# The second attention's softmax sums in eight copies a head, and a matrix that spreads their inverses

## The edit

A head's sums now lie in eight copies, 16 heads in 128 partitions, so that 128 columns of bank 6 hold them. VectorE inverts 128 columns, two TensorE matmuls against the 0/1 matrix `head_pick` spread the inverses to 256 columns of bank 7, ScalarE copies the output from bank 6 to SBUF, and VectorE multiplies the two. In a pass, VectorE now adds the projection of tile it-2 instead of it-1, the multiplication of tile it-1 stands behind `masked_scores`, and TensorE's projection stands last. The steps behind (normalisation, gate, choice, ranks, scatters) come one pass later.

```diff
-    SUM_AT = [t1 + 4 if t1 < 12 else t1 + 3 for _, t1 in GROUPS]
+    SUM_AT = [t1 + 5 if t1 < 12 else t1 + 4 for _, t1 in GROUPS]
     RANK_AT = [a + 1 for a in SUM_AT]
...
+        inverse = o_t[:, 0, 0:P]
...
-        head_ones = sb("head_ones", [P, VW1])
+        head_ones = sb("head_ones", [P, DC, VW1])
+        head_pick = sb("head_pick", [P, DC, P])
...
                     for half in range(2):
-                        link(nc.gpsimd.memset(head_ones[half * S2:(half + 1) * S2, half * DH1:(half + 1) * DH1], 1.0))
+                        for c in range(DC):
+                            a = c * DH1 + half * DH1 // 2
+                            link(nc.gpsimd.memset(head_ones[half * S2:(half + 1) * S2, c, a:a + DH1 // 2], 1.0))
+                    for c in range(DC):
+                        pick = head_pick[:, c].rearrange("p (r h d) -> p r h d", h=2, d=DH1)
+                        link(nc.gpsimd.affine_select(out=pick, in_=pick, compare_op=ALU.not_equal, fill=1.0, base=-c * DH1,
+                                                     pattern=[[-VW1, P // VW1], [-DH1 // 2, 2], [0, DH1]],
+                                                     channel_multiplier=1))
...
             def values(t):
                 pe.wait_ge(p1T_ready, t + 1)
                 if t >= 1:
-                    pe.wait_ge(o1_ready, t)
+                    pe.wait_ge(o1_copied, t)
...
+                for c in range(DC):
                     for j in range(c * KP1 // DC, (c + 1) * KP1 // DC):
                         i, r = PAIR_AT.index(j), j % (KP1 // DC) * VW1
-                        last = matmul(PS[6][r:r + VW1, D + c * P:D + (c + 1) * P], head_ones[:], PB[:, t % 2, i * P:(i + 1) * P])
+                        last = matmul(PS[6][r:r + VW1, D:D + P], head_ones[:, c], PB[:, t % 2, i * P:(i + 1) * P],
+                                      start=(c == 0), stop=(c == DC - 1))
                 last.then_inc(pv1, 1)
 
-            def project(t):
-                pe.wait_ge(o1_ready, t + 1)
+            def spread_inverse(t):
+                pe.wait_ge(inverse1, t + 1)
                 if t >= 1:
                     pe.wait_ge(x3_ready, t)
                 for c in range(DC):
+                    last = matmul(PS[7][:, c * P:(c + 1) * P], head_pick[:, c], inverse)
+                last.then_inc(spread1, 1)
+
+            def project(t):
+                pe.wait_ge(o1_ready, t + 1)
+                for c in range(DC):
                     last = matmul(PS[7][:, 0:D], oT[:, t % 2, c], wT[:, 3, c], start=(c == 0), stop=(c == DC - 1))
                 last.then_inc(proj_ps, 1)
...
-                pe.wait_ge(x3_ready, min(SUM_AT[g], NT))
+                pe.wait_ge(o1_ready, min(SUM_AT[g], NT))
+                pe.wait_ge(x3_ready, min(SUM_AT[g] - 1, NT))
...
-                for stage, t in ((attention_scores, it + 1), (probs_transpose, it),
-                                 (queries1, it + 2), (gate_scores, it - 3), (project, it - 1), (x2_transpose, it + 3),
-                                 (x3_transpose, it - 2), (values, it)):
+                for stage, t in ((attention_scores, it + 1), (probs_transpose, it), (spread_inverse, it - 1),
+                                 (queries1, it + 2), (gate_scores, it - 4), (x2_transpose, it + 3),
+                                 (x3_transpose, it - 3), (values, it)):
...
+                if 0 <= it - 1 < NT:
+                    project(it - 1)
...
+            def copy_output(t):
+                act.wait_ge(inverse1, t + 1)
+                if t >= 2:
+                    act.wait_ge(proj_ps, t - 1)
+                nc.scalar.activation(oT[:, t % 2].rearrange("p c n -> p (c n)"), PS[6][:, 0:D], ACT.Copy).then_inc(o1_copied, 1)
...
             for it in range(-1, NT + 6):
+                t = it - 1
+                if 0 <= t < NT:
+
+                    dve.wait_ge(pv1, t + 1)
+                    V.reciprocal(inverse, PS[6][:, D:D + P]).then_inc(inverse1, 1)
+                t = it - 2
+                if 0 <= t < NT:
+
+                    dve.wait_ge(proj_ps, t + 1)
+                    dve.wait_ge(x2b_ready, t + 1)
+                    at["x3", t] = mark(V.scalar_tensor_tensor(X[:, t], PS[7][:, 0:D], vfac[:, 2, t:t + 1], X[:, t],
+                                                              ALU.mult, ALU.add))
                 for g, (t0, t1) in enumerate(GROUPS):
                     if it == RANK_AT[g]:
                         ranks(g)
-                t, u = it - 1, (it - 1) % 2
                 if 0 <= t < NT:
-
-                    dve.wait_ge(pv1, t + 1)
-                    if t >= 2:
-                        dve.wait_ge(proj_ps, t - 1)
-                    out = oT[:, u].rearrange("p c n -> p (c n)")
-                    link(V.reciprocal(out, PS[6][:, D:2 * D]))
-                    V.tensor_tensor(out, PS[6][:, 0:D], out, ALU.mult).then_inc(o1_ready, 1)
+                    wait_step(at["x3", t])
+                    stats(X[:, t], mv[:, 4, t], x3_ready)
...
-                    if it == t1 + 4 == SUM_AT[g]:
+                    if it == t1 + 5 == SUM_AT[g]:
                         sum_choices(g)
-                    if it == t1 + 3:
+                    if it == t1 + 4:
                         choose(g)
...
                 t = it - 1
                 if 0 <= t < NT:
 
-                    dve.wait_ge(proj_ps, t + 1)
-                    dve.wait_ge(x2b_ready, t + 1)
-                    link(V.scalar_tensor_tensor(X[:, t], PS[7][:, 0:D], vfac[:, 2, t:t + 1], X[:, t], ALU.mult, ALU.add))
-                    stats(X[:, t], mv[:, 4, t], x3_ready)
+                    dve.wait_ge(spread1, t + 1)
+                    dve.wait_ge(o1_copied, t + 1)
+                    out = oT[:, t % 2].rearrange("p c n -> p (c n)")
+                    V.tensor_tensor(out, PS[7][:, 0:D], out, ALU.mult).then_inc(o1_ready, 1)
```

More of the change, by code:

```diff
@@ L336, in flamingo_kernel @@
         pv1 = sem("pv1")
+        o1_copied = sem("o1_copied")
+        inverse1 = sem("inverse1")
+        spread1 = sem("spread1")
         o1_ready = sem("o1_ready")
@@ L577, in _ @@
                     nc.gpsimd.memset(V1[:], 0.0)
+                    nc.gpsimd.memset(head_pick[:], 0.0)
                     link(nc.gpsimd.memset(head_ones[:], 0.0))
@@ L941, in x2_transpose @@
                     pe.wait_ge(x2T_ready, t)
-                if t >= 6:
-                    pe.wait_ge(x3T_ready, t - 5)
+                if t >= 7:
+                    pe.wait_ge(x3T_ready, t - 6)
                 for c in range(DC):
@@ L949, in x3_transpose @@
                 pe.wait_ge(xn3_ready, t + 1)
-                pe.wait_ge(x2T_ready, min(t + 5, NT))
+                pe.wait_ge(x2T_ready, min(t + 6, NT))
                 if t >= 1:
@@ L960, in queries1 @@
                     pe.wait_ge(q1_ready, t)
-                if t >= 6:
-                    pe.wait_ge(gate_ready, t - 5)
+                if t >= 7:
+                    pe.wait_ge(gate_ready, t - 6)
                 for ec in range(DC):
@@ L970, in gate_scores @@
                 pe.wait_ge(x3T_ready, t + 1)
-                pe.wait_ge(q1_ready, min(t + 5, NT))
+                pe.wait_ge(q1_ready, min(t + 6, NT))
                 if t >= 1:
@@ L1010, in values @@
                         matmul(PS[6][r:r + VW1, c * P:(c + 1) * P], V1[:, t // TB, j], PB[:, t % 2, i * P:(i + 1) * P])
+                for c in range(DC):
                     for j in range(c * KP1 // DC, (c + 1) * KP1 // DC):
                         i, r = PAIR_AT.index(j), j % (KP1 // DC) * VW1
-                        last = matmul(PS[6][r:r + VW1, D + c * P:D + (c + 1) * P], head_ones[:], PB[:, t % 2, i * P:(i + 1) * P])
+                        last = matmul(PS[6][r:r + VW1, D:D + P], head_ones[:, c], PB[:, t % 2, i * P:(i + 1) * P],
+                                      start=(c == 0), stop=(c == DC - 1))
                 last.then_inc(pv1, 1)
+            def spread_inverse(t):
+                pe.wait_ge(inverse1, t + 1)
+                if t >= 1:
+                    pe.wait_ge(x3_ready, t)
+                for c in range(DC):
+                    last = matmul(PS[7][:, c * P:(c + 1) * P], head_pick[:, c], inverse)
+                last.then_inc(spread1, 1)
             def project(t):
                 pe.wait_ge(o1_ready, t + 1)
-                if t >= 1:
-                    pe.wait_ge(x3_ready, t)
                 for c in range(DC):
@@ L1274, in exponentials @@
                 nc.scalar.activation(EB[:, t % 2], EB[:, t % 2], ACT.Exp).then_inc(exp1, 1)
-            for it in range(-4, NT + 5):
+            def copy_output(t):
[3 more added lines that the diff above has]
+                nc.scalar.activation(oT[:, t % 2].rearrange("p c n -> p (c n)"), PS[6][:, 0:D], ACT.Copy).then_inc(o1_copied, 1)
+            for it in range(-4, NT + 6):
                 for g, (t0, t1) in enumerate(GROUPS):
-                    if it == t1 + 4:
+                    if it == t1 + 5:
                         act.wait_ge(dexp_in, g + 1)
```

(26 more changed lines are left out.)

## What the kernel has to compute

```python
def _L1_xattn_ref(query, key, value, mask, wq, bq, wk, bk, wv, bv, wo, bo):
    B, S, D, H = (2, 512, 256, 16)
    DK = D // H
    ...
    scores = jnp.einsum('bhqd,bhkd->bhqk', q, k) / jnp.sqrt(jnp.float32(DK))
    scores = jnp.where(mask[:, None, :, :] == 0, -jnp.inf, scores)
    p_attn = jax.nn.softmax(scores, axis=-1)
    x = jnp.einsum('bhqk,bhkd->bhqd', p_attn, v)
    x = x.transpose(0, 2, 1, 3).reshape(query.shape[0], -1, H * DK)
    return jnp.einsum('bsd,ed->bse', x, wo) + bo
...
x = x + jnp.tanh(g_xattn[1]) * _L1_xattn_ref(_layernorm(x, axis=-1), ctx_1024, ctx_1024, mask_BxSxS2_ik0, ...)
x = x + jnp.tanh(g_ffn[1]) * _L1_ffn_ref(_layernorm(x, axis=-1), ...)   # 8 experts, the best 2 of each token
```

## The kernel as it stood

| | before |
|---|---|
| median of 3 executions | 579.56 us (577.45 to 581.29) |
| the profiled execution's own time | 580.11 us |
| its span in the profile | 578.0 us |
| mean granted TensorE clock | 0.813 of full speed |
| busy TensorE matmul / VectorE / ScalarE / GpSimd | 446.4 / 441.9 / 347.1 / 335.7 us |
| chain that ended last | VectorE 59%, TensorE 12%, issue 9%, GpSimd 8%, ScalarE 5% |

### Its profile

The page is one execution under the profiler, slowest core; times in us unless marked ns, Lnnn a source line. Parts: engine busy times, 40 slices in busy tenths (PEclk is TensorE's granted clock), DMA queues, the critical chain, the costliest instruction groups (busy, mean ns, idle before and its releaser), DMA issues.

```text
span 578.0 us, 11713 instructions
## 1 busy us (share of the span) xinstructions
PE 446.4 (77%) x3070; PEld 352.2 (61%) x3073; DVE 441.9 (76%) x2041; ACT 347.1 (60%) x927; POOL 335.7 (58%) x574
## 2 busy tenths in 40 slices
PE   3657695787785788679997987629999999999900
PEld 2445474565564333357886866514999999999900
DVE  6999999999993479867999999870356565666626
ACT  3564897676666598715776654221677777777600
POOL 7467767867865143554331455474377777777630
PEclk9985577555565799977999899657999999999965
DMA  9950200100000000009920000001122222222139
GB/s 240 260 113 19 60 20 21 36 19 19 2 1 2 0 1 1 1 16 359 381 93 20 21 20 21 19 12 28 39 69 73 74 75 73 74 66 71 55 121 346
DMA packets 49807, 42.51 MB, mean 74 GB/s; under 512 B 29288, under 2 KB 43280, under 8 KB 49360
## 3 DMA queue, kind: packets, MB, share of 16 engines
q1 hardware_dynamic: 44256, 29.40, 17.3%
q0 software_dynamic: 4768, 10.28, 5.7%
q10 hardware_dynamic: 720, 2.10, 0.9%
HBM read 32.07 MB, written 9.70 MB: 72 GB/s over the span
## 4 chain that ended last, share of the span: by engine, by line
DVE 59%; PE 12%; issue 9%; POOL 8%; ACT 5%; DVEq 3%; DMA 3%; SPq 0%; POOLq 0%; ACTq 0%
PE bank L710 11%; DVE R L1424 7%; DVE EPB L1430 6%; DVE oT L1827 5%; POOL rsx L695 4%; DVE wT L1902 3%; DVE nmax L1707 3%; DVE o_t L1891 3%; DVE st L1915 2%; DVEq L1889 2%; DVE EPB L1710 2%; DVE tmp L1910 2%; DMA WR<-result 2%; POOL rsx L694 2%; DVE EPB L1413 1%
## 5 line engine op out<-in xcount | busy, mean ns | idle before, releaser
L710 PEld LDWEIGHTS bank<-xT,EPB 128*128 128x128 f32 x624 | 75.6, 192 | 3.5 <-issue 1.6
L710 PE MATMUL bank<-xT,EPB 128*128 128x128 f32 x624 | 76.1, 275 | 1.1 <-ACT xT L1358 1.1
L710 PE MATMUL bank<-R,K 128*128 x312 | 73.6, 379 | 0.0
L485 POOL TENSOR_SCALAR rs<-mv 128x1 f32<-128x1 f32 (+1 forms) x68 | 16.3, 239 | 78.4 <-DVE mv L1385 32.7
L710 PEld LDWEIGHTS bank<-R,K 128*128 128x128 f32 x312 | 56.3, 190 | 6.1
L1902 DVE SCALAR_TENSOR_TENSOR wT<-tmp,mvx,R 128x256 f32<-128x256 f32 x39 | 19.7, 504 | 43.5 <-POOL rsx L695 43.5
L1424 DVE MAX8 R<-EPB 128x8 f32<-128x32 f32 x512 | 52.4, 175 | 0.1
L703 POOL DMA_INDIRECT wT<-tokens,tab x39 | 41.4, 1062 | 15.5 <-DMA tab<-slot_table 8.1
L688 POOL DMA_INDIRECT result<-wT,tab x39 | 40.0, 1025 | 12.1 <-issue 10.6
L710 PE MATMUL bank<-K,xT 128*128 128x256 f32 x64 | 31.3, 640 | 20.3 <-ACT xT L1135 20.3
L1355 ACT ACTIVATE EPB<-WR 128x1024 f32 x39 | 42.1, 1078 | 6.3 <-DVE tile_r L1879 6.1
(11 more groups left out here) (270 smaller groups left out, 1280.8 us busy)
## 6 DMA issues: line engine op xcount, KB each, us to landing
WR<-in_fside_Bx8xSxS_dram SPq DMA_DIRECT2D x16, 256.0 KB, 3.2
WR<-in_L_ffn_w_dram SPq DMA_DIRECT2D x2, 2048.0 KB, 12.1
R<-in_L_ffn_w_dram SPq DMA_DIRECT2D x2, 2048.0 KB, 21.4
X<-in_x_dram SPq DMA_DIRECT2D x4, 512.0 KB, 5.5
tokens<-XN SPq DMA_DIRECT2D x16, 128.0 KB
WR<-result SPq DMA_DIRECT2D x3, 512.0 KB, 7.1
WR<-result ACTq DMA_DIRECT2D x3, 512.0 KB, 7.5
out_dram<-X SPq DMA_DIRECT2D x3, 512.0 KB, 6.3
```

The lines of the kernel that those rows point to most:

```text
L710: return nc.tensor.matmul(out, lhsT, rhs, start=start, stop=stop)
```

## On the chip

Run time went up by 1.1%.

| | before | after |
|---|---|---|
| median | 579.30 us (4 executions) | 585.52 us (4 executions, 583.16 to 587.05) |
| ratio after to before | | 1.011, 95% interval 1.0073 to 1.0146 |
| span of the profiled execution | 578.0 us | 583.8 us |

What follows compares the result with a forecast made beforehand. The prediction took VectorE and TensorE to bound the first attention passes and VectorE alone the later ones. About 8 us gained, 8 us given back in the tail and 1 to 2 us of lower clock gave 581 us, range 575 to 587.

Steps and rivals of the forecast that it cites:

- The gain of the passes: Later ten attention passes: 0.5 us each, 5 us in all, plus some 3 us moved out; last reciprocal about 8 us earlier.
- The first six passes: Start of the second attention: no gain expected, since TensorE fills these passes as VectorE does and gets more work.
- the two added matmuls: Two more TensorE matmuls in each attention tile, put at about 0.3 us a tile by matmuls of that shape.
- The tail: From last reciprocal to end of scatters: 33 us instead of 24.6, 8 us more, all 18 scatters behind the last statistics step.
- TensorE's clock: At the experts' start: TensorE, idle longer behind its filler, may begin at a lower clock, costing 1 to 2 us.
- The way to 574 us: Strongest opposite case: later passes give 0.87 us each, first ones 0.4, total about 574 us; faster by over 1% had 0.15.

## Review

### Why the prediction was right, and which terms were too small

The main cause of the slower time is the order of GpSimd's work at the end of the attention. There GpSimd issues scatters, indirect DMAs that fill the experts' slot table, and in the same program order `rstd`, a step of the normalisation of each tile. The change moves every later step one pass on, so that the six scatters of tiles 7 to 9 stand behind the last tile's `rstd`, where 12 others already stood. Putting these six back ahead of it, and nothing else, brought the changed kernel from 585.52 to 577.22 us. Moving them behind it in the kernel before, with its attention as it was, took that from 579.86 to 587.38 us.

The measured 585.52 us lies in the upper part of the range of 575 to 587, and 1.1% over the kernel before. That is the outcome "slower by over 1%", to which the prediction gave 0.25, and not "within 1%", to which it gave 0.6; with an interval from 0.7 to 1.5% the runs hardly separate the two. The mechanism was the predicted one, a gain in the passes that the tail takes back; two terms on the way were too small.

- The gain of the passes. The prediction held that TensorE fills the first six passes as much as VectorE, so that a shorter reciprocal gives nothing there; that later passes give 0.5 us each, 5 us in all; and that 3 us of work leave the loop: 8 us at the last reciprocal. Measured: 6.0 us. The nine later passes gave 8.4 us, in about these two parts: VectorE was busy 11.5 us less in them, of which nine reciprocals are 7.1 and other work 4.3 us, while its idle time grew by 3.0 us. (TensorE's mean granted clock in these passes was 0.90 before and 1.00 after, but VectorE waited only 1.2 us for TensorE in them before, so the clock holds little of the gain.) The attention began 0.5 us later.
- The first six passes. They cost 1.95 us and did not stay equal: the first three took 0.3 us less in all, and each of the next three went from 5.70 to 6.46 us. The prediction saw that TensorE "gets more" there and priced that at nothing; this is the first mis-sized term. It had also read the two added matmuls too cheaply, at 0.3 us: the row that it used has 13.7 us in 104 records, and a float32 matmul of this shape stands in the trace as two records, so two matmuls come to 0.53 us. Of the 0.76 us, these matmuls take 0.45 us from their start to that of the next ones. The rest, by the trace and tested by no run, is a further gap of TensorE of 0.33 us ahead of the scores, which now follow the projection. With the spread in bfloat16, two matmul records in place of four, a pass got 0.28 us back.
- The tail. The prediction counted 33 us from the last reciprocal to the end of the scatters instead of 24.6. The trace shows 32.65 us instead of 24.58, and for the reasons given: GpSimd waits 5.03 us for the last statistics with 18 scatters behind them, each 1.26 us after the one before, and VectorE multiplies for the last projection only behind the choice of a group, from 368.65 us on. A scatter's row lasts 0.96 us, but behind the last one 2.58 us pass from its start until SyncE goes on to load the table. The Trainium skill ("Perfetto Trace Analysis", "DMA Instruction — SWDGE (GPSIMD)") says why a row can be the shorter of the two: the profile's end of such an instruction is the end of writing its descriptors, and not that of moving the data. The 0.96 and 2.58 us agree with that.
- TensorE's clock. The prediction gave 1 to 2 us to a lower clock at the start of the experts, behind a longer idle time. In the profile it was 3.9 us: the filler matmuls, which only keep TensorE busy until the experts, end at 399.59 us, TensorE does nothing until 404.08, and two expert tiles then run at a granted clock of 0.50, 1.2 GHz, in 9.52 us; at 2.4 GHz they took 5.62 before. With 18 more fillers they took 5.64 us at a granted 1.00, and the kernel 582.64 us, 2.9 us less. The Trainium skill ("TensorE: Matmul & The Clock Gate", "Loop structure matters more than you think") states that a matmul behind a long wait for a DMA runs cold, and the trace agrees: the two first tiles at 0.50 behind an idle 4.5 us. This is the second mis-sized term; two other executions lost 2.2 us there.

So the sum of 581 us missed 585.52 by 2 us in the first passes and by some 2.4 us in the clock; the gain of the later passes and the 8 us that the tail takes back were sized rightly. The way to 574 us that the prediction named, with 0.87 us in every later pass and 0.4 in the first, did not come: a reciprocal got only 0.79 us shorter, and VectorE, with 12.7 us of reciprocals less, idled 11.7 us ahead of them for TensorE (2.3 before).

### What to carry to other kernels

When a change moves a step one pass later in a software pipeline, follow it to the pipeline's end on every engine, also on one that is mostly idle: work that an engine did in program order while it would have waited can come to stand behind the wait, as the six scatters did here for some 8 us. Where two engines are full at once, relieving one gives little, and the work that pays for the relief costs its own time: once these passes were steady, each took 0.76 us more. A filler that keeps TensorE's clock up is sized to the wait behind it, so a shift of either end of that wait has to be followed by a new count.

### What the runs showed of the hardware

The price of an idle TensorE ahead of the experts differed between executions by the time at which the clock came back. Behind 4.5 us without matmuls both first tiles ran at 0.50 (3.9 us lost). Behind 7.7 us, in the old attention with late scatters, the first ran at 0.50 and the second at a mean of 0.79 (2.25 us lost). A longer idle time did not cost more. The granted clock of that idle stretch was already down to a mean of 0.73, where in the 4.45 us of the changed kernel it was 0.98, so a part of the slow time fell where TensorE had nothing to do:

```profile
399.80:407.40 7.60, 0.00 (x0) 0.00 (x0) 0.00 (x0) 0.00 (x0) 1.95 (x2) 0.73 0.10 18
```

Each of these is one execution.
